# A scan kernel with its image loop rolled up, its layer-norm statistics moved from ACT to POOL, and a second layer's halves spread over two steps

## The chip, the cores and the metric

One core of one Trainium2 chip. The metric is the time on the device in microseconds, median of several runs. PE is TensorE, DVE is VectorE, ACT is ScalarE, POOL is GpSimd and SP is SyncE, which only issues transfers here. All data are float32.

## The reference

Input x has 8 images of 48 x 48 pixels and 256 channels. Two layers, each with a residual:

```python
x = x + ss2d(group_norm(x))        # layer 0
x = x + lif(group_norm(x) @ W.T + b)   # layer 1, over the images as time
```

Layer 0 projects to 512 inner channels and a gate z, applies a 3 x 3 depthwise convolution, makes dt, B and C from it, and runs a selective scan over the 2304 pixels of an image with 16 states:

```python
dA = exp(dt_t[:, :, None] * A)
h  = dA * h + (dtN_t * B_t)[:, None, :] * x_t[:, :, None]
y  = einsum('bdn,bn->bd', h, C_t) + Dskip * x_t
...
y = (y - mu) / sqrt(var + 1e-5) * ln_g + ln_b
y = y * silu(z);  out = y @ W_out + b_out
```

Layer 1 is a leaky integrate-and-fire neuron whose time axis is the image number: v = v + (h - v)/2, a spike where v reaches 1, and v set to 0 there.

## The kernel before

**Tiles.** Each image b (8) is cut into K = 6 chunks k of 8 rows, T = 384 pixels. Channels lie on the 128 partitions, so the 512 inner channels are DC = 4 blocks and a chunk is 4 x 384 = 1536 columns; y lies the other way, pixels on partitions, as 3 tiles of 128 pixels x 512 channels.

**Steps.** Inside a chunk there are NS = 16 steps, one for each state n. The five engines run the same nest of images, chunks and steps, each with its own written order, and meet only at semaphores. In one step: POOL multiplies x by the broadcast row of B (`st`, L602, one step ahead of DVE), and adds the carry of the chunk before to the first column (L609, not in chunk 0 of an image); ACT computes the decay exp(dt*A) in two parts (L734), saves the last column as carry (L751); DVE scans in two parts of 1024 and 512 columns (L1059); PE transposes the 1536 states into `ht` (L1208); DVE adds tiles 0 and 1 times C to y (L1035), and tile 2 goes over ACT (`weighed`, L763) and POOL (`y`, L635), except in steps 8, 10 and 11, where DVE does it (L1045). The slots `st` are three deep.

**Around the steps.** `STEP_GROUPS` and `groups` say which other groups of PE fall into which step and who empties their bank: projections of the next chunk (`xh`, `cv`, `xp`, `dt`), exp and log of dt at step 9 (L780, L782, then POOL's addition L673), gate products `z0` to `z3` at steps 10 and 11, and the output product `wo`. There are two banks, `work`, taken in turn; `bank_turns` counts which group takes which bank, and every group waits until the one before in its bank was emptied.

**Layer norm of the chunk before** is in steps 1 to 3: ACT sums tile 2 (L882), makes the negative mean `ln_nm` (L888), squares with that bias and sums (L894), then `ln_ve` = Ln(sum/D + eps) (L899) and `ln_rs` = Exp(-0.5 ln_ve) (L902); POOL multiplies the two to `ln_nb` (L669); ACT normalises (L908).

**Layer 1** of the image before: chunk kc has two halves h of 128 channels. `L1_SLOTS` puts a chunk kc at slot 1 (k = 2, 3, 4: its halves at steps 1 and 2) or at slot 9 (k = 1, 2, 3). For each half PE makes `l{kc}_{h}`, DVE charges and fires (L1000, L1004), ACT copies the membrane (L855), DVE resets (L1015), which empties the bank. At slot 9 (`BOTH_AT`) both halves are at step 9: charge 0 ahead of the accumulation, then reset 0 and charge 1 at the end of the step, and reset 1 in step 10 behind the scan. Layer 1 is done in images 1 to 7 for the image before; the last one follows at the end.

**The image loop** is written out: `walk` calls `iteration(b, k)` with b a plain number, and every wait is for a constant. `does`, `turn` and `hold` know a second case, b as a register: then all kinds of work are done, the bank turns are a multiple of b plus a constant, and

```python
def hold(name, eng, b):
    if not isinstance(b, int):
        eng.sem_inc(s_hold[name], 1)
```

puts a semaphore increment between a wait and the instruction behind it.

Of the kernel before, what the change touches and what calls it, by code (L numbers as in the profile page):

```python
# [15 lines left out]
P = 128  # L16
# [27 lines left out]
L1_AT = {kc: k for k, taken in L1_SLOTS.items() for kc, _ in taken}  # L44
BOTH_AT = 9
TO_STEP = {1: 4, 9: 13}
# [34 lines left out]

def l1_step(a, h):

    return a if a == BOTH_AT else a + h


def groups(k, s):

    early, late, dve = (list(x) for x in STEP_GROUPS.get(s, ((), (), ())))
    for kc, a in L1_SLOTS.get(k, ()):  # L90
        dve += [(L1, f"l{kc}_{h}") for h in range(CH) if s == l1_step(a, h)]
        if s == TO_STEP[a]:
            early += [(L1, f"to{kc}_0"), (L1, f"to{kc}_1")]
    if k in TIN_CHUNKS and s in TIN_STEPS:
        kc = TIN_CHUNKS[k][TIN_STEPS.index(s)]
        early += [(TIN, f"ti{kc}_0"), (TIN, f"ti{kc}_1")]
    if k == 1:
        dve += {1: [(GN1, "gm1")], 2: [(GN1, "gv1")], 4: [(GN1, "b1")]}.get(s, [])
    if k == 4:
        dve += {10: [(TIN, "gm0")], 11: [(TIN, "gv0")]}.get(s, [])  # L100
    return early, dve, late
# [72 lines left out]
def vssm_lif_kernel(nc, x, w_in, conv_k, w_xproj, w_dt, b_dt, a_log, dskip, w_dtn, b_dtn, ln_g, ln_b,  # L174
                    w_out, b_out, w1, b1, out):
    ctx = ExitStack()
    with ctx:
# [65 lines left out]
        ln_rs = sb("ln_rs", [P, NT])  # L243
        eps = sb("eps", [P, 1])
        ln_nb = sb("ln_nb", [P, NT])
# [126 lines left out]
        def walk(eng, iteration):  # L372

            for k in range(2, K):
                iteration(-1, k)
            for b in range(B):
                for k in range(K):
                    iteration(b, k)
            for k in range(2):
                iteration(B, k)  # L380
# [149 lines left out]
        def _(pool):  # L530
# [3 lines left out]
            g.memset(far[:, :], FAR)  # L534
            g.memset(eps[:, :], LN_EPS)
            g.memset(units[:, 0:1], 0.5)
# [109 lines left out]
            def iteration(b, k):  # L646
# [4 lines left out]
                for s in range(NS):  # L651
# [13 lines left out]
                    if s < Y_LAG and POST in do:  # L665
                        accumulate_last(b, k, NS - Y_LAG + s, 1)
                    if s == Y_LAG + 1 and POST in do:
                        pool.wait_ge(s_lnact, q0 * 5 + 5)
                        g.tensor_tensor(ln_nb[:, :], ln_nm[:, :], ln_rs[:, :], ALU.mult).then_inc(s_lnp, 1)  # L669
# [32 lines left out]
        def _(act):  # L702
# [4 lines left out]
            def iteration(b, k):  # L707
# [166 lines left out]
                for s in range(NS):  # L874
                    early, _, late = groups(k, s)
                    yn = xb[:, :, :].rearrange("p c t -> p (c t)").rearrange("p (m d) -> p m d", m=NT)
                    if s == Y_LAG and post:
# [5 lines left out]
                                     accum_out=ln_sum[:, NTD:NT]).then_inc(s_lnact, 1)  # L883
                        act.wait_ge(s_lnact, q0 * 5 + 1)
                        act.wait_ge(s_y, (q0 + 1) * NS * NTD)
                        need(act, s_lnp, q0)
                        hold("act", act, b)
                        a.activation(ln_nm[:, :], ln_sum[:, :], ACT.Copy, scale=-1.0 / D).then_inc(s_lnact, 1)  # L888
                    if s == Y_LAG + 1 and post:

                        act.wait_ge(s_lnact, q0 * 5 + 2)
                        hold("act", act, b)
# [3 lines left out]
                        last.then_inc(s_lnact, 1)  # L896
                        act.wait_ge(s_lnact, q0 * 5 + 3)
                        hold("act", act, b)
                        a.activation(ln_ve[:, :], ln_ss[:, :], ACT.Ln, scale=1.0 / D, bias=eps[:, :]).then_inc(s_lnact, 1)  # L899
                        act.wait_ge(s_lnact, q0 * 5 + 4)  # L900
                        hold("act", act, b)
                        a.activation(ln_rs[:, :], ln_ve[:, :], ACT.Exp, scale=-0.5).then_inc(s_lnact, 1)  # L902
                    if s == Y_LAG + 2 and post:

                        act.wait_ge(s_lnp, q0 + 1)
                        hold("act", act, b)
# [21 lines left out]
                    for kc, a0_step in (L1_SLOTS.get(k, ()) if L1 in do else ()):  # L928
                        for h in range(CH):
                            if s == l1_step(a0_step, h):  # L930
                                copy_membrane(kc, h)
                    for kind, name in late:
# [17 lines left out]
        def _(dve):  # L950
# [67 lines left out]
            def accumulate(b, k, n, before, m):  # L1018
# [13 lines left out]
                if n == NS - 1:  # L1032
                    need(dve, s_lnact, q * 5 - 3)
                    total = ln_sum[:, m:m + 1]
# [28 lines left out]
            def iteration(b, k):  # L1063
# [7 lines left out]
                for s in range(NS):  # L1071
                    for h in range(2):
                        if main:
                            scan(b, k, s, h)
                        if h == 1 and L1 in do:
                            for kc, a in L1_SLOTS.get(k, ()):
                                if a == BOTH_AT and s == a + 1:
                                    reset(b, k, kc, 1)
                                if a == BOTH_AT and s == a:
                                    charge_and_fire(b, k, kc, 0)  # L1080
                                if a != BOTH_AT and s in (a, a + 1):
                                    charge_and_fire(b, k, kc, s - a)
# [24 lines left out]
                    if L1 in do:  # L1107
                        for kc, a in L1_SLOTS.get(k, ()):
                            if a == BOTH_AT and s == a:
                                reset(b, k, kc, 0)  # L1110
                                charge_and_fire(b, k, kc, 1)
                            if a != BOTH_AT and s in (a, a + 1):
                                reset(b, k, kc, s - a)
# [278 lines left out]
```

## Time and profile before

| | |
|---|---|
| median of 3 runs | 4428.85 us (4428.25 to 4436.42) |
| profiled execution | 4428.25 us, its span 4426.4 us |
| instructions | 64288 |
| busy: DVE / POOL / PE / ACT | 92% / 89% / 81% / 76% |
| chain that ended last | POOL 25%, DVE 24%, issue 19%, PE 18%, ACT 12% |

The span is the time from the first to the last instruction of one execution. Busy counts only instructions that an engine itself carries out; waits, increments and register instructions are the sequencer's and count as idle. Idle time on an engine matters only where another one waits for it.

### The profile page before, as it was taken

What the parts mean: (1) busy time and instruction counts of PE and PEld (TensorE: products, weight loads), DVE (VectorE), ACT (ScalarE), POOL (GpSimd) and SP (SyncE); (2) the same over time, 40 slices, a digit from 0 to 9 for tenths busy, and PEclk for the clock granted to TensorE, in tenths of its full rate; (3) what the DMA queues carried; (4) which work ended last, traced back from release to release, by engine and by line L of the source; (5) the groups of instructions that cost most, each with busy time, mean ns of one, the idle gap of its engine ahead of it and who ended that gap; (6) DMA issues with size and microseconds to landing.
All of it is one profiled execution on the core that took longest, in us unless ns stands there. A gap on an engine that the chain in (4) does not pass through costs nothing.

```text
span 4426.4 us, 64288 instructions
## 1 busy us (share of the span) xinstructions
PE 3602.1 (81%) x20244; PEld 2236.2 (51%) x20244; DVE 4075.7 (92%) x4065; ACT 3355.7 (76%) x5830; POOL 3943.9 (89%) x2518
## 2 busy tenths in 40 slices
PE   6788888888888888888888878887888888878876
PEld 3445445555555555555545555554554555545544
DVE  3999999999999999999999999999999999999995
ACT  3777787777777777777787777877777777878774
POOL 3999999889998899988999889988899888999994
PEclk8899999988999989998999989989999989999987
DMA  4223223232233223322232223322232223222310
GB/s 125 71 82 96 83 61 99 87 96 65 78 93 97 79 61 98 91 82 75 75 100 82 79 72 98 88 75 75 88 98 71 75 76 108 84 61 84 96 54 22
DMA packets 189295, 363.22 MB, mean 82 GB/s; under 512 B 27416, under 2 KB 164120, under 8 KB 188960
## 3 DMA queue, kind: packets, MB, share of 16 engines
q1 hardware_dynamic: 188960, 359.12, 27.7%
q8 instruction: 166, 2.72, 0.3%
q14 instruction: 169, 1.38, 0.1%
HBM read 289.84 MB, written 69.21 MB: 81 GB/s over the span
## 4 chain that ended last, share of the span: by engine, by line
POOL 25%; DVE 24%; issue 19%; PE 18%; ACT 12%; DMA 0%; DVEq 0%; POOLq 0%; ACTq 0%; SPq 0%
POOL st L602 20%; DVE st L1059 17%; PE ht L1208 7%; DVE y L1035 3%; POOL y L635 3%; ACT decay L734 3%; PE work L1279 2%; PE work L1245 1%; ACT weighed L763 1%; PE work L1250 1%; POOL dt L673 1%; PE work L1240 1%; ACT xb L894 1%; PE work L1299 1%; PE work L1181 1%
## 5 line engine op out<-in xcount | busy, mean ns | idle before, releaser
L1059 DVE TENSOR_TENSOR_SCAN st<-decay,st 128x1024 f32<-128x1024 f32 (+1 forms) x1536 | 2730.8, 1778 | 140.7 <-ACT decay L734 71.1
L602 POOL TENSOR_TENSOR st<-xc,bbc 128x1536 f32<-128x1536 f32 x768 | 2653.4, 3455 | 17.8 <-DMA bbc<-brow 12.0
L734 ACT ACTIVATE decay<-dt,neg_a 128x1024 f32<-128x1024 f32 (+1 forms) x1536 | 1360.2, 900 | 454.3 <-DVE st L1059 450.4
L1208 PE MATMUL ht<-ident,st 128*128 128x128 f32 x9216 | 1392.1, 301 | 357.4 <-DVE st L1059 304.4
L1208 PEld LDWEIGHTS ht<-ident,st 128*128 128x128 f32 x9216 | 1147.0, 154 | 706.6 <-DVE st L1059 491.2
L1035 DVE SCALAR_TENSOR_TENSOR y<-ht,ct,y 128x512 f32<-128x512 f32 x1536 | 1119.3, 729 | 63.6 <-PE ht L1208 63.5
L635 POOL TENSOR_TENSOR y<-y,weighed 128x512 f32<-128x512 f32 x624 | 793.0, 1271 | 229.8 <-ACT weighed L763 227.1
L763 ACT ACTIVATE weighed<-ht,ct 128x512 f32<-128x512 f32 x624 | 426.6, 684 | 294.6 <-PE ht L1208 291.0
L1245 PE MATMUL work<-xn,win 128*128 128x384 f32 x768 | 339.8, 586 | 139.9 <-DVE volt L1015 101.4
L1181 PE MATMUL work<-tri,conv_w 96*32 96x384 f32 x4608 | 417.2, 495 | 9.1 <-issue 5.9
L1240 PE MATMUL work<-xn,win 128*128 128x480 f32 x768 | 356.0, 588 | 4.8 <-ACT xn L866 3.2
L1245 PEld LDWEIGHTS work<-xn,win 128*128 128x128 f32 x768 | 161.2, 226 | 262.7 <-DVE volt L1015 123.0
L1279 PE MATMUL work<-xb,wo 128*128 128x384 f32 x768 | 268.3, 493 | 2.0 <-ACT xb L719 1.5
L673 POOL TENSOR_TENSOR dt<-xb,dt 128x1536 f32<-128x1536 f32 x48 | 165.2, 3442 | 100.8 <-ACT dt L782 100.8
L1181 PEld LDWEIGHTS work<-tri,conv_w 96*32 96x32 f32 x4608 | 131.1, 110 | 203.3 <-issue 196.1
L644 POOL TENSOR_TENSOR xb<-xb,y 128x384 f32<-128x384 f32 x192 | 188.4, 1001 | 17.2 <-ACT xb L719 17.0
L1240 PEld LDWEIGHTS work<-xn,win 128*128 128x128 f32 x768 | 143.1, 200 | 114.9 <-issue 95.5
L1286 PEld LDWEIGHTS work<-skip_diag,xc 128*128 128x128 f32 x1152 | 148.9, 192 | 102.6 <-DVE img L1098 70.8
L1262 PE MATMUL work<-xp,wdt 40*128 40x384 f32 x384 | 186.2, 604 | 4.0 <-ACT dt L813 3.2
L1286 PE MATMUL work<-skip_diag,xc 128*128 128x128 f32 x1152 | 155.7, 278 | 38.6 <-DVE img L1098 38.6
L1279 PEld LDWEIGHTS work<-xb,wo 128*128 128x128 f32 x768 | 139.9, 192 | 84.4 <-ACT ot L719 3.6
L609 POOL TENSOR_TENSOR st<-st,cs 128x4 f32<-128x4 f32 x640 | 133.2, 208 | 50.2
(112 smaller groups left out, 3484.7 us busy)
## 6 DMA issues: line engine op xcount, KB each, us to landing
bbc<-brow SPq DMA_DIRECT2D x192, 768.0 KB, 6.1
tri<-rows_of_xh SPq DMA_DIRECT2D x576, 200.0 KB, 3.9
rows_of_xh<-xhp SPq DMA_DIRECT2D x192, 250.0 KB, 2.4
out_dram<-ot SPq DMA_DIRECT2D x43, 384.0 KB, 3.9
xin<-in_x_dram SPq DMA_DIRECT2D x42, 384.0 KB, 3.3
st<-in_x_dram SPq DMA_DIRECT2D x6, 384.0 KB, 5.4
out_dram<-y SPq DMA_DIRECT2D x4, 384.0 KB, 2.5
brow<-xp SPq DMA_DIRECT2D x48, 24.0 KB, 1.5
```

The costliest lines, as they stand in the source:

```text
L602: u = g.tensor_tensor(slot, xc[:, kq % 2, :, :], bbc[:, piece_slot(kq, p), n % PIECE, :].unsqueeze(1).to_broadcast([P, DC, T]), ALU.mult)
L635: g.tensor_tensor(y[:, kq % 2, NTD, :], y[:, kq % 2, NTD, :], weighed[:, n % 2, :], ALU.add).then_inc(s_y2, 1)
L734: a.activation(flat(decay[:, :, :])[:, lo:hi], flat(dt[:, (k + ahead) % 2, :, :])[:, lo:hi], ACT.Exp, scale=neg_a[:, n:n + 1]).then_inc(s_ ...
L763: a.activation(weighed[:, n % 2, :], ht[:, NTD, :], ACT.Copy, scale=ct[:, kq % 2, NTD * NS + n:NTD * NS + n + 1]).then_inc(s_wt, 1)
L1035: v.scalar_tensor_tensor(out=y[:, kq % 2, m, :], in0=ht[:, m, :], scalar=ct[:, kq % 2, m * NS + n:m * NS + n + 1], in1=y[:, kq % 2, m, :], ...
L1059: v.tensor_tensor_scan(state[:, lo:hi], flat(decay[:, :, :])[:, lo:hi], state[:, lo:hi], 0.0 if h == 0 else state[:, lo - 1:lo], ALU.mult, ...
L1181: last = t.matmul(work[g * Q:(g + 1) * Q, i, 0:T].rearrange("p (r w) -> p r w", w=W), conv_w[:, c * NQ + g, dx, :], tri[:, c % 2, g, :, dx ...
L1208: last = t.transpose(ht[:, m, c * P:(c + 1) * P], st[:, j, c, m * P:(m + 1) * P], ident[:, :])
L1240: last = t.matmul(work[:, i, 0:HALO], win[:, h, c * P:(c + 1) * P], xn[:, (kc + 1) % 3, h, :], start=h == 0, stop=h == CH - 1)
L1245: last = t.matmul(work[:, i, 0:T], win[:, h, D + c * P:D + (c + 1) * P], xn[:, xn0, h, W:W + T], start=h == 0, stop=h == CH - 1)
L1279: last = t.matmul(work[:, i, 0:T], wo[:, c, h * P:(h + 1) * P], zs[:, c, :], start=c == 0, stop=c == DC - 1)
L1286: last = t.matmul(work[:, i, c * P:(c + 1) * P], xc[:, par, c, m * P:(m + 1) * P], skip_diag[:, c, :], start=True, stop=True)
```

## The change

Three things. (1) `walk` keeps images -1, 0, 7 and 8 written out and puts images 1 to 6 into one loop over a register b, on every engine; waits in it are for values computed from b. (2) The layer-norm statistics: mean, variance and reciprocal root become three operations of POOL (multiply-add, multiply-add, power), and ACT keeps the sum, the squares and the normalisation. (3) `BOTH_AT` and `l1_step` go: the two halves at slot 9 are at steps 9 and 10, each with its charge behind the second scan part and its reset at the end of the step.

```diff
-BOTH_AT = 9
-def l1_step(a, h):
-    return a if a == BOTH_AT else a + h
...
     for kc, a in L1_SLOTS.get(k, ()):
-        dve += [(L1, f"l{kc}_{h}") for h in range(CH) if s == l1_step(a, h)]
+        if s in (a, a + 1):
+            dve.append((L1, f"l{kc}_{s - a}"))
...
-            for b in range(B):
+            for k in range(K):
+                iteration(0, k)
+            with eng.Fori(1, B - 1, 1) as b:
                 for k in range(K):
                     iteration(b, k)
+            for k in range(K):
+                iteration(B - 1, k)
...
+                    if s == Y_LAG and POST in do:
+                        pool.wait_ge(s_y, (q0 + 1) * NS * NTD)
+                        pool.wait_ge(s_lnact, q0 * 2 + 1)
+                        hold("pool", pool, b)
+                        g.tensor_scalar(ln_nm[:, :], ln_sum[:, :], -1.0 / D, 0.0, ALU.mult, ALU.add).then_inc(s_lnp, 1)
                     if s == Y_LAG + 1 and POST in do:
-                        pool.wait_ge(s_lnact, q0 * 5 + 5)
+                        pool.wait_ge(s_lnact, q0 * 2 + 2)
+                        hold("pool", pool, b)
+                        g.tensor_scalar(ln_ve[:, :], ln_ss[:, :], 1.0 / D, LN_EPS, ALU.mult, ALU.add).then_inc(s_lnp, 1)
+                        pool.wait_ge(s_lnp, q0 * 4 + 2)
+                        g.tensor_tensor(ln_rs[:, :], ln_ve[:, :], half_neg[:, 0:NT], ALU.pow).then_inc(s_lnp, 1)
+                        pool.wait_ge(s_lnp, q0 * 4 + 3)
                         g.tensor_tensor(ln_nb[:, :], ln_nm[:, :], ln_rs[:, :], ALU.mult).then_inc(s_lnp, 1)
...
-                        act.wait_ge(s_lnact, q0 * 5 + 1)
-                        act.wait_ge(s_y, (q0 + 1) * NS * NTD)
-                        need(act, s_lnp, q0)
-                        hold("act", act, b)
-                        a.activation(ln_nm[:, :], ln_sum[:, :], ACT.Copy, scale=-1.0 / D).then_inc(s_lnact, 1)
                     if s == Y_LAG + 1 and post:
-                        act.wait_ge(s_lnact, q0 * 5 + 2)
+                        act.wait_ge(s_lnp, q0 * 4 + 1)
...
-                        a.activation(ln_ve[:, :], ln_ss[:, :], ACT.Ln, scale=1.0 / D, bias=eps[:, :]).then_inc(s_lnact, 1)
...
-                        a.activation(ln_rs[:, :], ln_ve[:, :], ACT.Exp, scale=-0.5).then_inc(s_lnact, 1)
...
-                                if a == BOTH_AT and s == a + 1:
-                                    reset(b, k, kc, 1)
-                                if a == BOTH_AT and s == a:
-                                    charge_and_fire(b, k, kc, 0)
-                                if a != BOTH_AT and s in (a, a + 1):
+                                if s in (a, a + 1):
                                     charge_and_fire(b, k, kc, s - a)
...
-                            if a == BOTH_AT and s == a:
-                                reset(b, k, kc, 0)
-                                charge_and_fire(b, k, kc, 1)
-                            if a != BOTH_AT and s in (a, a + 1):
+                            if s in (a, a + 1):
                                 reset(b, k, kc, s - a)
```

## Rows read from the trace of the kernel before

**Rows 1.** The page, busy us (share of the span) x instructions.

```profile
PE 3602.1 (81%) x20244; PEld 2236.2 (51%) x20244; DVE 4075.7 (92%) x4065; ACT 3355.7 (76%) x5830; POOL 3943.9 (89%) x2518
```

**Rows 2.** Stretches, chunks 0, 2, 5 of image 4: length; PE, PEld, DVE, ACT, POOL busy.

```profile
2222.40:2305.10 82.70, 68.83 (x417) 41.63 (x416) 79.78 (x76) 67.78 (x120) 79.22 (x38) 0.98 0.27 79
...
2396.50:2491.70 95.20, 77.72 (x442) 48.92 (x441) 89.01 (x92) 73.05 (x131) 82.18 (x54) 0.91 0.30 87
...
2678.30:2761.30 83.00, 65.95 (x384) 38.68 (x383) 80.06 (x75) 64.61 (x98) 81.67 (x52) 0.96 0.27 81
```

**Rows 3.** Timeline of POOL, chunk 5 of image 4: start, us, instruction.

```profile
2703.19 3.47 POOL L602 TENSOR_TENSOR st<-xc,bbc 128x1536 f32<-128x1536 f32 x1
2706.74 0.21 POOL L609 TENSOR_TENSOR st<-st,cs 128x4 f32<-128x4 f32 x1
2706.89 1.27 POOL L635 TENSOR_TENSOR y<-y,weighed 128x512 f32<-128x512 f32 x1
2708.12 3.44 POOL L602 TENSOR_TENSOR st<-xc,bbc 128x1536 f32<-128x1536 f32 x1
```

**Rows 4.** The waits, whole span: us in total, times, longest.

```profile
POOL y L635 <- ACT weighed L763: 227.1, 184, 3.8
...
DVE y L1035 <- PE ht L1208: 63.5, 104, 1.6
...
DVE st L1059 <- POOL st L609: 39.2, 43, 2.0
```

**Rows 5.** Groups by line: busy us, mean ns | idle before, releaser.

```profile
L569 POOL TENSOR_TENSOR gn_rs<-gn_ve,half_neg 128x2 f32<-128x2 f32 x16 | 11.3, 708 | 24.9 <-DVE gn_ve L987 24.9
...
L571 POOL TENSOR_TENSOR gn_mr<-gn_mu,gn_rs 128x2 f32<-128x2 f32 x16 | 3.1, 195 | 1.3
...
L669 POOL TENSOR_TENSOR ln_nb<-ln_nm,ln_rs 128x3 f32<-128x3 f32 x48 | 9.3, 193 | 4.0 <-ACT ln_rs L902 4.0
...
L899 ACT ACTIVATE ln_ve<-ln_ss,eps 128x3 f32<-128x3 f32 x48 | 14.2, 297 | 1.6
...
L902 ACT ACTIVATE ln_rs<-ln_ve 128x3 f32<-128x3 f32 x48 | 9.8, 204 | 1.5
```

**Rows 6.** Timeline of POOL, step 2 of chunk 0, image 4.

```profile
2235.87 1.28 POOL L635 TENSOR_TENSOR y<-y,weighed 128x512 f32<-128x512 f32 x1 [1.23 <-ACT weighed L763]
```

**Rows 7.** The chain, order of time: two semaphore instructions of DVE (start, us).

```profile
2015.87 0.02 DVEq L1030
...
2015.97 0.02 DVEq L1056
```

**Rows 8.** L634's semaphore instruction (first and last start), then POOL's timeline there.

```profile
L634 POOLq EVENT_SEMAPHORE  x1: 17/17/17, 2045.0 to 2045.0; - x1
...
2045.04 0.21 POOL L609 TENSOR_TENSOR st<-st,cs 128x4 f32<-128x4 f32 x1
```

**Rows 9.** Timeline of DVE, steps 9 to 11 of chunk 3, image 3.

```profile
2010.78 0.62 DVE L1015 SCALAR_TENSOR_TENSOR volt<-work,units,volt 128x384 f32<-128x384 f32 x1 [1.17 <-ACT volt L855]
2011.31 0.62 DVE L1000 SCALAR_TENSOR_TENSOR work<-work,b1s,volt 128x384 f32<-128x384 f32 x1
2011.96 0.62 DVE L1004 SCALAR_TENSOR_TENSOR ob<-work,units,img 128x384 f32<-128x384 f32 x1
...
2017.45 0.59 DVE L1015 SCALAR_TENSOR_TENSOR volt<-work,units,volt 128x384 f32<-128x384 f32 x1
...
2018.62 2.28 DVE L1059 TENSOR_TENSOR_SCAN st<-decay,st 128x1024 f32<-128x1024 f32 x1
2021.92 0.75 DVE L1035 SCALAR_TENSOR_TENSOR y<-ht,ct,y 128x512 f32<-128x512 f32 x1 [1.02 <-PE ht L1208]
```

**Rows 10.** Transfers: the queue that loads instructions (packets, MB, share); issues of `brow`.

```profile
q8 instruction: 166, 2.72, 0.3%
...
brow<-xp SPq DMA_DIRECT2D x48, 24.0 KB, 1.5
```

**Rows 11.** Timeline of PE, the second z product of the same chunk.

```profile
2018.10 2.93 PE L1245 MATMUL work<-xn,win 128*128 128x384 f32 x4 [4.12 <-DVE volt L1015]
```

More of the change, by code:

```diff
@@ L243, in vssm_lif_kernel @@
         ln_rs = sb("ln_rs", [P, NT])
-        eps = sb("eps", [P, 1])
         ln_nb = sb("ln_nb", [P, NT])
@@ L534, in _ @@
             g.memset(far[:, :], FAR)
-            g.memset(eps[:, :], LN_EPS)
             g.memset(units[:, 0:1], 0.5)
@@ L896, in iteration @@
                         last.then_inc(s_lnact, 1)
-                        act.wait_ge(s_lnact, q0 * 5 + 3)
-                        hold("act", act, b)
-                        a.activation(ln_ve[:, :], ln_ss[:, :], ACT.Ln, scale=1.0 / D, bias=eps[:, :]).then_inc(s_lnact, 1)
-                        act.wait_ge(s_lnact, q0 * 5 + 4)
-                        hold("act", act, b)
-                        a.activation(ln_rs[:, :], ln_ve[:, :], ACT.Exp, scale=-0.5).then_inc(s_lnact, 1)
                     if s == Y_LAG + 2 and post:
-                        act.wait_ge(s_lnp, q0 + 1)
+                        act.wait_ge(s_lnp, q0 * 4 + 4)
                         hold("act", act, b)
@@ L928, in iteration @@
                     for kc, a0_step in (L1_SLOTS.get(k, ()) if L1 in do else ()):
-                        for h in range(CH):
-                            if s == l1_step(a0_step, h):
-                                copy_membrane(kc, h)
+                        if s in (a0_step, a0_step + 1):
+                            copy_membrane(kc, s - a0_step)
                     for kind, name in late:
@@ L1032, in accumulate @@
                 if n == NS - 1:
-                    need(dve, s_lnact, q * 5 - 3)
+                    need(dve, s_lnp, q * 4 - 3)
                     total = ln_sum[:, m:m + 1]
```

## The prediction, on record before the change was run

> **What bounds the kernel now.** I read the page's busy line first, then the stretches between the first scans of neighbouring chunks, then the timelines of DVE, POOL and PE inside them, then the waits. DVE is busy 92% of the span and POOL 89% [rows 1], so the averages name two engines. The stretches of image 4 part them [rows 2]. Chunk 5 lasts 83.0 us, of which POOL works 81.67 and DVE 80.06. Chunk 2 lasts 95.2 us, DVE 89.01, POOL 82.18: it carries the second layer's work on DVE and has 13 us of idle POOL. Chunks 0 and 5 are thus within 2 to 4 us of both engines' work; chunks 1 to 4 belong to DVE and to what it waits for. POOL's own step in chunk 5 is a closed row without idle: product, carry, `y` addition, from 2703.19 to the next product 4.93 us later (1.27 and 0.21 us for the small ones) [rows 3]. DVE has 3 us to spare beside it [rows 2]. The waits say what is left: POOL waits 227 us for ACT's `weighed`, and DVE waits 39 us for POOL's carry addition, 43 times [rows 4]. Those 39 us are where a longer POOL step is felt at once.
>
> The sum is made against the profiled execution, 4428.25 us (span 4426.4 us); the median of the three runs, 4428.85 us, is the same within 0.02%. A change under 0.2% (9 us) can't be told from none.
>
> **Part 1: layer-norm statistics from ACT to POOL, 48 times.** ACT loses L899 (0.30 us), L902 (0.20 us) and L888, an operation of the same small shape as L902: 0.7 us a chunk. POOL gets a multiply-add like L669 (0.19 us) for the mean, one for the variance, and the power. The nearest power is L569, 0.71 us on 2 columns; here it has 3, and I take 0.71. Two waits of POOL for itself come between, 1.3/16 = 0.08 us each as before L571. Together 0.19 + 0.19 + 0.71 + 0.16 = 1.25 us a chunk [rows 5]. Where POOL has idle time at that step it is free: in chunk 0 it stood 1.23 us before the `y` addition, waiting for ACT [rows 6], and ACT's `weighed` now comes 0.5 us sooner because Ln and Exp no longer stand ahead of it. In chunk 5 POOL has nothing to hide it: 8 x 1.25 = 10 us. In chunks 0 to 4 POOL idles 3.5 us (chunk 0) to 13 us (chunk 2) [rows 2]: 0, and 1.25 x 40 = 50 us if that cover were gone. The new waits of POOL are met when it comes to them, as ACT's sum and squares stand ahead of the `weighed` that POOL's `y` addition has just waited for. The new wait of ACT, for the mean, is the one to fear: behind it stand the squares, `weighed` and the next decay, for which DVE waits, and POOL gives the mean only after a product and an addition; 0.6 us of it in every chunk would be 29 us. I take 10 us less 2 for scans that waited for the decay behind Ln and Exp: +8. Bounds: -5 and +30 us.
>
> **Part 2: images 1 to 6 in a loop with a register for b.** Nothing in the trace of before shows a register instruction, so its price is bounded: below by zero, above by the nearest sequencer rows. Two semaphore instructions of DVE in a row stand 0.10 us apart, though each shows 0.02 us [rows 7]. I take 0.10 us a register instruction, and one for each wait whose value depends on b (two is the upper bound: a product and a sum).
> What hides them? A sequencer that runs ahead of its engine. It doesn't get past an unmet wait: POOL's semaphore instruction of L634, whose `weighed` had long been there, ran only as the carry addition L609 before it was released at 2045.04 [rows 8]. So what follows L609 in program order, the two waits of L635, has only L609's own 0.16 us as cover, and those were used up already (L609 at 2706.74, L635 at 2706.89 [rows 3]). Two values x 0.10 us = 0.20 us a step on POOL. The three or four values ahead of the next product lie behind the `y` addition of 1.27 us, those of L609 behind the product of 3.5 us: free. In chunk 0 there is no L609: free. Chunk 5 pays in full: 15 x 0.20 = 3.0 us, 6 images, 18 us. In chunks 1 and 4, where most of the rest of those 39 us fall, I charge 5 steps each: 2 x 5 x 0.20 x 6 = 12 us. POOL: 30 us.
> DVE's waits ahead of scans and accumulations lie behind instructions of 0.65 to 2.3 us: free. Not free are the waits that `hold` keeps apart from their instruction, where DVE waits for itself: L1004 starts 0.65 us after L1000, which takes 0.62 [rows 9], so the wait's value, the standing wait and the increment all show: 0.2 us, 12 times an image, 14 us for six, and 6 us for the held resets and statistics. DVE: 20 us, less if their waits hide them.
> ACT and PE: each evacuation behind the short carry copy and each group of transposes gets a value or two. In chunks 1 to 4, where DVE waits for the states of PE (63.5 us in all [rows 4]), I charge five steps 0.1 us: 4 x 5 x 0.1 x 6 = 12 us. Sum for values: 62 us; bounds 0 and 124.
> Five back edges: each engine jumps to code that it left an image ago. The instruction queue moved 2.72 MB in 166 packets, 16 KB each, and the nearest small transfer, `brow` with 24 KB, lands 1.5 us after its issue [rows 10]. I take 2.5 us an edge, since engines with queued work hide some and those that lose it hand it on: 12 us; bounds 0 and 5 x 8 = 40 us (all engines one after the other).
> The Trainium skill speaks for both ends. "Runtime: NRT & Kernel Launch", section Instruction fetch mechanics, says that code is prefetched in sequence and that a taken branch outside the two pages held must fetch its target first; "Advanced Engine Details and Errata", section Control Flow Timing, prices a compare-and-branch at about 108 ns. By the second alone five edges would be an estimated 0.5 us and the sum 12 us lower; by the first my term stands. No row of before has a loop in it.
>
> **Part 3: the two halves at slot 9 (chunks k = 1, 2, 3) at steps 9 and 10, not both at 9.** No DMA moves and the two work banks are taken in the same order (l0, l1, z0, z1). In chunk 3 of image 3, DVE waits 1.17 us for ACT's membrane copy, resets half 0 at 2010.78, charges half 1 at 2011.31 and resets it at 2017.45 [rows 9]. The charge (1.2 us) moves behind the next scan, the reset behind that and one accumulation. DVE's work is the same and so is the wait of 1.17 us. By adding up the durations the scan of step 11 starts where it did, at 2018.6. But the reset of half 1 now ends at about 2018.7, not at 2018.06, and PE's second z product waits for just that bank: 4.12 us of idle, then 2.93 us from 2018.10 [rows 11]. The transposes of step 10 are queued behind it on PE, and DVE already waits 1.02 us for them at 2021.92 [rows 9]. So 0.6 us x 3 chunks x 7 images = 13 us. Bounds: -27 us, if the 1.2 to 1.3 us of idle at that step went away in all 21, and +25 us if ACT's gate and table loads behind z come late as well.
>
> **The sum.** 4428.25 + 8 + 62 + 12 + 13 = 4523 us.
>
> **Rivals.**
> (a) *The loop is hidden.* If register instructions are fused, or the sequencer has done them before the wait ends, values and edges cost nothing, and 4428 + 8 + 13 = 4449 us; without the 13, 4436, no change by the measure above. For it: DVE's long instructions leave room. Against it: POOL's closed row [rows 3]. The Trainium skill says, "Advanced Engine Details and Errata", Sequencer Loop and Engine Queue Depths, that other instructions are read and queued (8 deep on GpSimd) while one waits. By that rule the sum would be 4461 us; the row of L634 [rows 8] shows the sequencer held, so far.
> (b) *Faster.* One mechanism: the split of step 9 frees ACT and PE, which stood for DVE there, so the 1.17 us wait vanishes, 21 x 1.3 = 27 us, giving about 4401 us. It decides only if the loop costs under 18 us. The wait of rows 9 hangs on ACT's two decays ahead of the copy, which the change doesn't move, and that speaks against it.
> (c) *Sequencers become the bound.* If a value takes four instructions of 0.10 us, POOL gets 0.8 us after each L609, 4.93 + 0.7 = 5.6 us a step: 15 x 0.7 x 6 = 63 us for chunk 5, some 5 us for each of the other five, 150 us, and DVE 4 x 20 = 80: about 4428 + 63 + 150 + 80 + 33 = 4750 us. For it: six waits a step on POOL and eight on DVE. Against it: their values are simple multiples of b.
>
> **Chances.** Forecast (loop costs 30 to 180 us) 0.64; (a) 0.14, half of it within 0.2%; (b) 0.11; (c) 0.11; the rest of "same" is the low end of the forecast, 0.01. The upper bounds add to 4428 + 30 + 124 + 40 + 25 = 4647, and a part of (c) is to be held as well: the range is 4430 to 4680 us and leaves out (b) and most of (c), some 0.2. Faster 0.11, same 0.08, slower 0.81.
>
> **What would show it.** Right: in chunk 5 the distance L609 to L635 grows from 0.15 to about 0.35 us and the chunk from 83 to 87 us; images 1 to 6 are longer by over 10 us while image 0 is longer by under 5; POOL has three more small instructions a chunk, 1.25 us; L1000 to L1004 at 0.85 us; at five places, one image apart, all engines pause about 2.5 us; DVE waits for PE's states at step 11 for 1.6 instead of 1.0 us. Wrong: steps of images 1 to 6 as long as those of before (then values are hidden), DVE's small gaps beside every instruction (then (c)), or a step 9 of chunks 1 to 3 that is shorter by more than step 10 is longer.

## The result and the profile after the change

The changed kernel takes 4500.53 us (median of 4, 4500.12 to 4503.28); the kernel before, on the same chip, took 4428.55. The ratio is 1.0162 with a 95% interval of 1.0144 to 1.0179: slower by 72 us. The forecast was 4523.

The page of the changed kernel, engines' busy time (share of the span) and instructions; then the queue that loads instructions:

```profile
span 4503.0 us, 74479 instructions
PE 3586.6 (80%) x20244; PEld 2240.9 (50%) x20244; DVE 4078.2 (91%) x4065; ACT 3334.3 (74%) x5686; POOL 4010.6 (89%) x2661
...
q8 instruction: 189, 3.10, 0.3%
```

Against [rows 1], DVE does the same work, POOL 67 us more and ACT 21 us less, and the kernel is 72 us longer. These are not the same microseconds: the layer-norm part alone (experiment 1) gives POOL 63 us more work and costs 19. The instruction queue moved 0.38 MB more than in [rows 10]; experiment 1 moves 2.72 MB as before and the loop alone 3.10, so the difference is the loop's.

The same three chunks of image 4 as in [rows 2], their lengths between first scans, then PE, PEld, DVE, ACT, POOL busy, granted clock, DMA share, GB/s:

```profile
2262.51:2345.81 83.30, 66.11 (x396) 40.85 (x397) 79.77 (x75) 66.05 (x115) 77.87 (x40) 0.96 0.26 76
2436.40:2533.30 96.90, 78.70 (x442) 50.23 (x441) 89.10 (x92) 72.70 (x128) 83.67 (x57) 0.91 0.29 84
2724.10:2812.50 88.40, 69.94 (x405) 42.58 (x403) 80.19 (x75) 65.34 (x97) 85.56 (x56) 0.94 0.29 84
```

Chunk 5 grew by 5.4 us, chunk 2 by 1.7, chunk 0 by 0.6. From first scan to first scan, image 0 grew by 7.1 us and images 1 to 6 by 10.5 each on average; image 7 grew by 3.7 from its first scan to its last. Only images 1 to 6 run in the loop, but the others grew too. One image of one profile is a rough measure, though: image 0 lasts 509.2 us in the kernel before and 515.4 in the profile of experiment 2 (the split alone), whose code is the same there.

Step lengths say where (starts of neighbouring scans, mean over images 1 to 6, us):

| chunk, step | before | after |
|---|---|---|
| chunk 5, step 3 | 4.71 | 6.12 |
| chunk 0, step 3 | 4.81 | 5.62 |
| chunk 1, step 4 | 6.84 | 7.78 |
| chunks 2 to 4, step 1 / 2 | 6.54 / 6.38 | 6.80 / 6.76 |
| chunk 3, steps 9 / 10 / 11 | 10.82 / 5.19 / 6.46 | 9.63 / 6.78 / 7.02 |
| chunk 5, step 15 (ends at the back edge) | 5.77 | 9.06 |

Image 6 leaves the loop and takes no back edge; over images 1 to 5 alone the last row is 9.69 us, 3.9 us more per edge.

**Layer norm.** Timeline of the changed kernel, steps 2 to 4 of chunk 5 in image 5: POOL, ACT, DVE.

```profile
3292.36 1.28 POOL L632 TENSOR_TENSOR y<-y,weighed 128x512 f32<-128x512 f32 x1
3293.72 0.20 POOL L672 TENSOR_SCALAR ln_ve<-ln_ss 128x3 f32<-128x3 f32 x1
3294.00 0.87 POOL L674 TENSOR_TENSOR ln_rs<-ln_ve,half_neg 128x3 f32<-128x3 f32 x1
3294.95 0.19 POOL L676 TENSOR_TENSOR ln_nb<-ln_nm,ln_rs 128x3 f32<-128x3 f32 x1
3295.13 3.46 POOL L599 TENSOR_TENSOR st<-xc,bbc 128x1536 f32<-128x1536 f32 x1
3298.66 0.21 POOL L606 TENSOR_TENSOR st<-st,cs 128x4 f32<-128x4 f32 x1
...
3295.26 2.22 ACT L904 ACTIVATE xb<-y,ln_nb,ln_rs 128x512 f32<-128x512 f32 x3 [1.81 <-POOL ln_nb L676]
3297.39 0.67 ACT L770 ACTIVATE weighed<-ht,ct 128x512 f32<-128x512 f32 x1
3297.97 1.71 ACT L741 ACTIVATE decay<-dt,neg_a 128x1024 f32<-128x1024 f32 x2
...
3299.10 2.29 DVE L1054 TENSOR_TENSOR_SCAN st<-decay,st 128x1024 f32<-128x1024 f32 x1 [1.69 <-ACT decay L741]
```

Read it from the bottom: the scan waits 1.69 us for a decay, the decay is queued behind the normalisation, which waited 1.81 us for `ln_nb`. POOL starts the variance only after its `y` addition, then needs 1.4 us until `ln_nb` is there. In the kernel before, neither ACT nor this scan waits at that place. But the row names only what came last. The scan also needs POOL's carry addition (L606), and that ended at 3298.87, just 0.23 us before the scan: POOL's own row had slipped by almost as much as ACT's. Which of the two costs the time is what experiment 7 shows. (This step of image 5 is 6.44 us long; the mean of the six is 6.12.)

**The pace of POOL**, chunk 5 of image 4, against [rows 3]:

```profile
2755.02 3.45 POOL L599 TENSOR_TENSOR st<-xc,bbc 128x1536 f32<-128x1536 f32 x1
2758.55 0.21 POOL L606 TENSOR_TENSOR st<-st,cs 128x4 f32<-128x4 f32 x1
2758.71 1.26 POOL L632 TENSOR_TENSOR y<-y,weighed 128x512 f32<-128x512 f32 x1
2759.94 3.46 POOL L599 TENSOR_TENSOR st<-xc,bbc 128x1536 f32<-128x1536 f32 x1
```

It is unchanged: 0.16 us from carry addition to `y` addition, 4.92 us from product to product.

**The slot-9 halves**, against [rows 9] and [rows 11]: DVE, then PE, steps 10 and 11 of chunk 3, image 3.

```profile
2048.81 0.60 DVE L995 SCALAR_TENSOR_TENSOR work<-work,b1s,volt 128x384 f32<-128x384 f32 x1
2049.65 0.62 DVE L999 SCALAR_TENSOR_TENSOR ob<-work,units,img 128x384 f32<-128x384 f32 x1 [0.24 <-DVE work L995]
2050.19 0.74 DVE L1030 SCALAR_TENSOR_TENSOR y<-ht,ct,y 128x512 f32<-128x512 f32 x1
2051.03 0.62 DVE L1010 SCALAR_TENSOR_TENSOR volt<-work,units,volt 128x384 f32<-128x384 f32 x1
2051.57 2.28 DVE L1054 TENSOR_TENSOR_SCAN st<-decay,st 128x1024 f32<-128x1024 f32 x1
2055.38 0.75 DVE L1030 SCALAR_TENSOR_TENSOR y<-ht,ct,y 128x512 f32<-128x512 f32 x1 [1.54 <-PE ht L1196]
...
2051.70 2.93 PE L1233 MATMUL work<-xn,win 128*128 128x384 f32 x4 [5.78 <-DVE volt L1010]
```

The reset (2051.03) now comes just ahead of the scan of step 11, not an accumulation earlier; PE's z product starts 0.13 us after that scan's start, where it was 0.52 us ahead of it, and DVE waits 1.54 us for the states instead of 1.02. From L995 to L999 there are 0.84 us, where L1000 and L1004 had 0.65.

**The back edge**, from image 3 to 4: ACT, POOL and DVE.

```profile
2261.17 0.60 ACT L726 ACTIVATE y<-work 128x512 f32<-128x512 f32 x1 [3.48 <-issue]
...
2258.77 3.44 POOL L599 TENSOR_TENSOR st<-xc,bbc 128x1536 f32<-128x1536 f32 x1 [0.55 <-issue]
...
2262.51 2.29 DVE L1054 TENSOR_TENSOR_SCAN st<-decay,st 128x1024 f32<-128x1024 f32 x1 [3.67 <-POOL st L599]
```

The branches themselves, each engine's sequencer: duration in ns, smallest, median, largest, then first and last start in us.

```profile
L372 POOLq COMPARE_BRANCH  x6: 40/45/50, 1154.5 to 3910.5; - x6
...
L372 DVEq COMPARE_BRANCH  x6: 59/72/72, 1157.9 to 3913.9; - x6
```

DVE's compare-and-branch of this edge stands at 2258.37 and took 0.07 us; the first instruction of its target stands at 2262.31, 3.94 us later (3.5 to 4.4 us at the five edges). The row names POOL's product as what ended the wait, but that is only the last semaphore event before the scan: the hinted kernel of the fifth experiment starts the same scan while that product is still running.

### The profile page after: what moved, and what is told of

It reads as the page before. It is cut to its first block, busy times and chain, and to the rows that moved or that the text cites. A ratio compares the mean times of both kernels' runs of the same rounds, so it can differ in the third digit from the quotient of the medians.

```text
span 4503.0 us, 74479 instructions
## 1 busy us (share of the span) xinstructions
PE 3586.6 (80%) x20244; PEld 2240.9 (50%) x20244; DVE 4078.2 (91%) x4065; ACT 3334.3 (74%) x5686; POOL 4010.6 (89%) x2661
## 4 chain that ended last, share of the span: by engine, by line
POOL 34%; issue 26%; PE 15%; DVE 15%; ACT 7%; DVEq 1%; POOLq 1%; DMA 0%; ACTq 0%; SPq 0%
POOL st L599 28%; DVE st L1054 11%; PE ht L1196 6%; DVE y L1030 2%; POOL y L632 2%; PE work L1267 2%; ACT decay L741 2%; PE work L1233 2%; PE work L1238 1%; PE work L1228 1%; POOL xb L641 1%; POOL st L606 1%; PE work L1274 1%; ACT L931 1%; PE work L1169 1%
## 5 line engine op out<-in xcount | busy, mean ns | idle before, releaser
L1196 PE MATMUL ht<-ident,st 128*128 128x128 f32 x9216 | 1372.5, 300 | 444.1 <-DVE st L1054 369.0
L1169 PE MATMUL work<-tri,conv_w 96*32 96x384 f32 x4608 | 434.8, 512 | 19.1 <-ACT xc L726 13.1
L606 POOL TENSOR_TENSOR st<-st,cs 128x4 f32<-128x4 f32 x640 | 134.2, 210 | 55.2 <-POOL st L599 9.7
L1250 PE MATMUL work<-xp,wdt 40*128 40x384 f32 x384 | 163.0, 535 | 4.9 <-ACT dt L820 3.6
```

What stands on the lines that cost most here:

```text
L1169: last = t.matmul(work[g * Q:(g + 1) * Q, i, 0:T].rearrange("p (r w) -> p r w", w=W), conv_w[:, c * NQ + g, dx, :], tri[:, c % 2, g, :, dx ...
L1196: last = t.transpose(ht[:, m, c * P:(c + 1) * P], st[:, j, c, m * P:(m + 1) * P], ident[:, :])
```

## The experiments

Each is timed against the kernel before on the same chip; that kernel's median was 4430.05 us (experiments 1 to 4), 4428.89 (5 to 8) and 4430.19 (9 to 12).

**1 to 3. Each part alone, and 4, two of them together.** The edits are hunks of the diff shown ahead: (1) those that touch `ln_`, `eps`, `s_lnact` and `s_lnp`; (2) those with `BOTH_AT` and `l1_step`; (3) this one:

```
-            for b in range(B):
+            for k in range(K):
+                iteration(0, k)
+            with eng.Fori(1, B - 1, 1) as b:
                 for k in range(K):
                     iteration(b, k)
+            for k in range(K):
+                iteration(B - 1, k)
```

> Only the layer-norm statistics go to POOL; no loop, step 9 as before. By the prediction's term: 4428 + 8 = 4436 us, bounds 4423 to 4458. By the theory formed from the trace after (ACT stands at the normalisation until POOL's power is done, and the decay of step 4, for which DVE waits, is queued behind it; image 0, which is in no loop, was 7.0 us longer): 8 x 5 to 7 = 40 to 56 us, 4468 to 4484 us, with step 4 of chunk 5 longer by over 1 us.

> Only the two halves of slot 9 go to steps 9 and 10. By the prediction's term: 4428 + 13 = 4441 us. Rival b (it frees ACT and PE): 4401 us. Rival that it is neutral: within 4 us of 4428.

> Only the loop over images 1 to 6. By the prediction's terms: 62 for the values and 12 for the edges, 4502 us. By the theory formed from the trace after (DVE idle 3.7 us at each of five back edges, values hidden: POOL's step in chunk 5 stayed 4.91 us): 4428 + 18 to 22 = 4446 to 4450 us.

> The whole change but the loop. If the parts add up it is the changed kernel, 4500.5, less what the loop alone costs: by the prediction's terms 4449 us, by the other theory (loop 18 to 22 us) 4478 to 4483 us.

| part | measured, us | ratio [interval] | minus before |
|---|---|---|---|
| layer norm (1) | 4448.71 | 1.0042 [1.0029, 1.0056] | +19 |
| split (2) | 4449.10 | 1.0045 [1.0031, 1.0058] | +19 |
| loop (3) | 4468.30 | 1.0080 [1.0066, 1.0093] | +38 |
| layer norm and split (4) | 4471.62 | 1.0094 [1.0078, 1.0109] | +42 |

The parts add up to 76 us, the whole measured 72: all three cost time, and they are nearly independent; each interval is some 6 us to either side. Of what was expected, (1) lies inside the prediction's bounds (4423 to 4458), and the 4468 to 4484 us formed from the trace missed: they took the 7.1 us of image 0 for layer norm alone. (2) is 8 us above 4441, and both of its rivals are out. (3) lies between its two expectations and met neither: 4502 is too high, 4446 to 4450 too low. (4) too lies between its two.

In (1), in images 1 to 7, steps 2 and 3 of chunk 5 are longer by 1.34 us together, those of chunk 0 by 0.36, and step 4 of chunk 1 by 0.79. In image 0 steps 2 to 4 of chunks 1 to 5 are 4.5 us longer. Together that is 7 x 2.49 + 4.5 = 22 us, inside the interval of the 19. Not all of it runs over ACT. In (1) ACT waits for `ln_nb` in 20 of 48 chunks, in images 1 to 7 only in chunks 0 and 5 (and once behind the last). In chunk 1 it is POOL that comes late: behind the layer norm follow a product, a carry and a `y` addition, then the group norm and the second layer's weights, the next product and its carry addition, without idle, and the scan of step 5 waits for that. DVE there in image 3, first before, then in (1):

```profile
1792.29 2.29 DVE L1059 TENSOR_TENSOR_SCAN st<-decay,st 128x1024 f32<-128x1024 f32 x1 [1.97 <-POOL st L609]
...
1802.84 2.29 DVE L1056 TENSOR_TENSOR_SCAN st<-decay,st 128x1024 f32<-128x1024 f32 x1 [2.74 <-POOL st L607]
```

In (2) steps 9 to 11 of chunk 3 are 9.43, 6.38 and 6.97, in (3) steps 1 and 2 of chunks 2 to 4 and the last of chunk 5 (9.13 us) have the lengths of the whole change. In (2) chunk 4, which has nothing of slot 9, is also 1.4 us longer; so it is in experiment 6 (1.5 us), which leaves slot 9 as it was, so this need not be the split's.

**5. The loop alone, its back edge hinted.**

```
-            with eng.Fori(1, B - 1, 1) as b:
+            with nc.Fori(1, B - 1, 1, engines=OrderedEngineSet([eng.engine]), hint_back_edge=True) as b:
```

> The loop alone, with a prefetch hint for each engine's back edge. If the 38 us of the loop alone (4468 us) hold 17 to 20 us of five stalled back edges, this gives 4448 to 4452 us and no pause of 3 to 4 us at the edges; if the edges are cheap and the waits' values cost the 38 us, 4465 us or more.

Measured: 4448.37 us, 1.0041 [1.0029, 1.0053], 17 us less than experiment 3 by the ratios, 20 by the medians. The last step of chunk 5 fell from 9.13 to 6.26 us, which is 17 us over the six images. Timeline of DVE and POOL there:

```profile
2237.12 2.29 DVE L1064 TENSOR_TENSOR_SCAN st<-decay,st 128x1024 f32<-128x1024 f32 x1 [0.34 <-issue]
...
2236.12 3.46 POOL L607 TENSOR_TENSOR st<-xc,bbc 128x1536 f32<-128x1536 f32 x1
```

DVE's branch stands at 2236.31 and the first instruction of its target at 2236.85: 0.54 us, not 3.94. So 17 to 20 us are the fetch of code at the five edges, 3 to 4 us each. By the steps the edges cost 20 us in experiment 3 (4.0 each) and 3 us here (0.56 each). The rest of the loop's 38 us, some 16 to 18, is not at the edges.

**6. The standing waits without the loop**: `hold` increments always, in all images, and every wait stays a constant.

```
-            if not isinstance(b, int):
-                eng.sem_inc(s_hold[name], 1)
+            eng.sem_inc(s_hold[name], 1)
```

> No loop and no registers: the kernel before with the increment between wait and instruction that the loop body has, in all images. If the standing waits cost the rest of the loop (some 18 us in six images), 8 images give +15 to +25 us, 4445 to 4455 us, with steps 1 and 2 of chunks 2 to 4 longer by 0.2 to 0.4 us; if the register values do, under +6 us.

Measured: 4456.46 us, 1.0067 [1.0053, 1.0082], +28 over all images, a little above what was expected. Six of the eight would be 21 us, and 24 if it is layer 1 alone, which runs in seven. DVE in steps 1 and 2 of chunk 3, image 3:

```profile
1972.70 0.60 DVE L999 SCALAR_TENSOR_TENSOR work<-work,b1s,volt 128x384 f32<-128x384 f32 x1
1973.45 0.62 DVE L1003 SCALAR_TENSOR_TENSOR ob<-work,units,img 128x384 f32<-128x384 f32 x1
1973.98 0.74 DVE L1034 SCALAR_TENSOR_TENSOR y<-ht,ct,y 128x512 f32<-128x512 f32 x1
1974.82 0.62 DVE L1014 SCALAR_TENSOR_TENSOR volt<-work,units,volt 128x384 f32<-128x384 f32 x1
```

From L999 to L1003 0.75 us (before 0.63 to 0.66), from L1034 to L1014 0.84 (before 0.66). Steps 1 and 2 of chunks 2 to 4 are 6.78 and 6.70 us, nearly as with registers (6.81 and 6.76 in experiment 3). So a wait parted from its instruction by an increment costs 0.1 to 0.2 us on DVE. The 1047 increments stand on ACT (367), DVE (376), SP (200) and POOL (104), and the run prices them together: 21 us in six images against the 16 to 18 of the loop off its edges. Nothing is left that the register values would have to account for, within the 6 us or so of both intervals.

**7. Layer-norm part, ACT's normalisation of step 3 behind that step's `weighed`, decay and carry.**

```
-                    if s == Y_LAG + 2 and post:
-                        act.wait_ge(s_lnp, q0 * 4 + 4)
...
                     for kind, name in early:
...
                         save_carry(s)
...
+                    if s == Y_LAG + 2 and post:
+                        act.wait_ge(s_lnp, q0 * 4 + 4)
...
                     for kind, name in late:
                         if kind in do:
```

> Layer-norm statistics on POOL, and ACT's normalisation of step 3 put behind the decay and carry of step 4 instead of ahead of them. If the 19 us of the move come from the decay queued behind ACT's wait for POOL, they shrink to 0 to 8 us, 4430 to 4438 us; if they are POOL's added work, 4445 us or more.

Measured: 4571.84 us, 1.0320 [1.0306, 1.0334]: the expectation missed by far. The waits, us in total, times, longest:

```profile
PE work L1270 <- ACT xb L927: 203.6, 48, 9.5
DVE y L1032 <- PE ht L1205: 195.1, 141, 4.1
```

Normalised pixels come too late for PE, which has the transposes of the states queued behind that product in every chunk; DVE's wait for states went from 63.5 to 195 us. So the normalisation can't be moved a place down: step 4 grew by 1.2 to 3.6 us in every chunk, and step 5 of chunk 1 by 2.9 (the mean granted clock of TensorE was 0.893 here and 0.915 in experiment 1; what that adds was not separated). The total therefore says nothing of the mechanism, but step 3 of chunk 5 does. Image 4 there: ACT, POOL, DVE.

```profile
2777.64 1.12 ACT L742 ACTIVATE decay<-dt,neg_a 128x1024 f32<-128x1024 f32 x1 [0.30 <-DVE st L1056]
...
2777.46 0.19 POOL L677 TENSOR_TENSOR ln_nb<-ln_nm,ln_rs 128x3 f32<-128x3 f32 x1
2777.62 3.44 POOL L600 TENSOR_TENSOR st<-xc,bbc 128x1536 f32<-128x1536 f32 x1
2781.13 0.21 POOL L607 TENSOR_TENSOR st<-st,cs 128x4 f32<-128x4 f32 x1
...
2781.44 2.29 DVE L1056 TENSOR_TENSOR_SCAN st<-decay,st 128x1024 f32<-128x1024 f32 x1 [1.36 <-POOL st L607]
```

The decay is there 2.7 us ahead of the scan, and the scan still waits 1.36 us, now for POOL's carry addition. The step is 6.13 us on average, against 4.71 before and 6.32 in experiment 1. So in chunk 5 POOL's own longer row costs 1.4 us, and the decay behind ACT's wait adds 0.2 at most. Chunk 0 divides evenly: its step 3, 4.81 us before and 5.55 in experiment 1, is 5.20 here, with the scan waiting 0.45 us for POOL's product.

**8. Split, with z1 a step later.**

```
-    10: ([], [(POST, "z0"), (POST, "z1")], []),
-    11: ([], [(POST, "z2"), (POST, "z3")], []),
+    10: ([], [(POST, "z0")], []),
+    11: ([], [(POST, "z1"), (POST, "z2"), (POST, "z3")], []),
```

(POOL's gate 1 moves from step 11 to 12.)

> The split of slot 9 with the second z product at step 11, behind the transposes of step 10 (and its gate at step 12). If the 19 us of the split are the transposes queued behind that product, 4428 to 4438 us, and DVE's wait for the states at step 11 goes from 1.4 us to near none; if they come from elsewhere, 4445 us or more.

Measured: 4534.50 us, 1.0237 [1.0223, 1.0251], 85 us more than the split alone. Step 11 did fall to 5.33 us in chunks 1 to 3 and DVE's wait in it is gone, so that wait is z1's (in the kernel before too, where it was 1.02 us); but three z products now stand ahead of the next transposes, step 12 grew to 8.1 us and more, in all six chunks. PE there, and DVE's wait:

```profile
2068.95 4.89 PE L1232 MATMUL work<-xn,win 128*128 128x384 f32 x8
2074.41 1.56 PE L1232 MATMUL work<-xn,win 128*128 128x384 f32 x4 [0.56 <-ACT xb L714]
...
2076.44 0.75 DVE L1029 SCALAR_TENSOR_TENSOR y<-ht,ct,y 128x512 f32<-128x512 f32 x1 [1.24 <-PE ht L1195]
```

**9. Layer-norm part, the power replaced.**

```
-                        g.tensor_tensor(ln_rs[:, :], ln_ve[:, :], half_neg[:, 0:NT], ALU.pow).then_inc(s_lnp, 1)
+                        g.tensor_tensor(ln_rs[:, :], ln_ve[:, :], half_neg[:, 0:NT], ALU.mult).then_inc(s_lnp, 1)
```

> The layer-norm part alone, with POOL's power (0.86 us on 3 columns) replaced by a multiplication of the same operands, so the reciprocal root is left out of the output and only the time is read. Theory: the part's 19 us come from the chain in front of ACT's normalisation (variance, power, product on POOL), behind which the decay of step 4 is queued. A multiplication of that shape should take about 0.2 us, so each of the 48 chunks gets some 0.65 us of the 1.8 us wait back where it counts: 4448.7 falls to about 4435 us (4430 to 4440), and step 3 of chunk 5 from 6.32 to about 5.6 us. Rival: the cost lies in POOL's other added operations and waits, or in the mean; then it stays within 5 us of 4448.7 and step 3 of chunk 5 at 6.2 or more.

The kernel leaves the reciprocal root out of the output. Measured: 4436.06 us (11 runs), 1.0008 [0.9999, 1.0017]. 13 of the 19 us are gone. Groups by line, ACT's normalisation and POOL's power, first in experiment 1, then, in the second fence, here:

```profile
L905 ACT ACTIVATE xb<-y,ln_nb,ln_rs 128x512 f32<-128x512 f32 x144 | 106.6, 807 | 26.6 <-POOL ln_nb L677 25.7
...
L675 POOL TENSOR_TENSOR ln_rs<-ln_ve,half_neg 128x3 f32<-128x3 f32 x48 | 41.5, 865 | 4.0
```

With the multiplication:

```profile
L905 ACT ACTIVATE xb<-y,ln_nb,ln_rs 128x512 f32<-128x512 f32 x144 | 106.7, 808 | 12.2 <-POOL ln_nb L677 12.2
...
L675 POOL TENSOR_TENSOR ln_rs<-ln_ve,half_neg 128x3 f32<-128x3 f32 x48 | 9.4, 195 | 4.0
```

0.67 us less per power, and ACT's wait halves from 25.7 to 12.2 us, 0.67 in each of its 20 times; step 3 of chunk 5 fell from 6.32 to 5.69 us. Step 4 of chunk 1, where ACT doesn't wait, fell as well, from 7.63 to 6.97. A shorter power shortens POOL's row and ACT's wait alike, so this run shows that the power's length is most of the cost, and not by which of the two ways.

**10. Variance and power on POOL, the mean's scaling left on ACT.** 

```
+                        g.tensor_scalar(ln_ve[:, :], ln_ss[:, :], 1.0 / D, LN_EPS, ALU.mult, ALU.add).then_inc(s_lnp, 1)
...
+                        g.tensor_tensor(ln_rs[:, :], ln_ve[:, :], half_neg[:, 0:NT], ALU.pow).then_inc(s_lnp, 1)
...
                         a.activation(ln_nm[:, :], ln_sum[:, :], ACT.Copy, scale=-1.0 / D).then_inc(s_lnact, 1)
...
-                        a.activation(ln_ve[:, :], ln_ss[:, :], ACT.Ln, scale=1.0 / D, bias=eps[:, :]).then_inc(s_lnact, 1)
...
-                        a.activation(ln_rs[:, :], ln_ve[:, :], ACT.Exp, scale=-0.5).then_inc(s_lnact, 1)
```

> Half of the layer-norm part: the variance and the power on POOL, the mean's scaling left on ACT as before. Theory (the power's latency is the cost, the mean's wait is not): the same 19 us as the whole part, 4445 to 4452 us. Rival, the prediction's own fear (ACT waits for POOL's mean with squares, weighed and decay behind it): 4430 to 4438 us, since that wait is gone.

Measured: 4451.28 us, 1.0044 [1.0030, 1.0058]: the same as experiment 1 within the intervals. The mean's move shows no cost. In the changed kernel ACT waited 0.8 us in all for POOL's `ln_nm`.

**11. The whole change, back edge hinted** (the edit of experiment 5).

> The whole change with the loop's back edge hinted, so that its target is fetched ahead. If the 20 us that the hint took off the loop alone are independent of the other parts: 4500.5 - 20 = 4480 us (4474 to 4487), last step of chunk 5 at about 6.3 us instead of 9.06. Rival: the pauses at the back edges are partly slack in the whole change (other waits take their place): 4490 us or more.

Measured: 4488.84 us, 1.0128 [1.0112, 1.0143], less than the whole change by 12 us by the medians and 15 by the ratios. The last step of chunk 5 is 6.25 us as expected, 2.81 less, 17 us over the six images. The median lies between the two expectations; with intervals of 6 us to either side, this gain and that of experiment 5 can't be told apart.

**12. The opposite of the split: slot 1 joined too.** 

```
-BOTH_AT = 9
+BOTH_AT = (1, 9)
...
-    return a if a == BOTH_AT else a + h
+    return a if a in BOTH_AT else a + h
```

(and `in` for `==` at its other uses.)

> The opposite of the split: before, with the two halves of slot 1 (chunks 2 and 3) also served at one step, not at two. If the cost of the split is a second bank's reset that comes late in a step with POOL and PE behind it, joining slot 1 saves up to 0.6 us in each of 14 chunks, about 8 us: 4421 us (4415 to 4428). Rival: at step 1 DVE isn't waiting for z or copies at all, so joining only lengthens step 1 as much as it shortens step 2: 4427 to 4433 us; or the second half's reset moves against the transposes of step 2 and it is slower, 4435 to 4445 us.

(There are three chunks with slot 1, k = 2, 3, 4, so 21 places, not 14.) Measured: 4475.26 us, 1.0107 [1.0091, 1.0123]: slower by 45, and by 30 more than the worst that was expected. Steps 1, 2 and 3 of chunk 3 went from 6.53, 6.38 and 4.67 us to 7.74, 6.07 and 5.94. The second reset now ends in step 2, and the product for which PE waits stands ahead of the transposes of step 3. DVE and PE in step 3:

```profile
1979.52 0.60 DVE L1015 SCALAR_TENSOR_TENSOR volt<-work,units,volt 128x384 f32<-128x384 f32 x1
...
1984.57 0.75 DVE L1035 SCALAR_TENSOR_TENSOR y<-ht,ct,y 128x512 f32<-128x512 f32 x1 [1.00 <-PE ht L1208]
...
1980.17 3.33 PE L1181 MATMUL work<-tri,conv_w 96*32 96x384 f32 x24 [2.54 <-DVE volt L1015]
```

Joining is no good in itself, nor is splitting: by these rows, what counts at either slot is which product of PE needs the bank that the last reset empties, and how soon transposes follow it. For slot 9 experiment 8 bears this out; for slot 1 it is read from the trace and not tested. None of these kernels is faster than the one before.

## Why the prediction came out as it did

The sum of 4523 us was 22 us above the measured 4500.5. The sign was right, and all three parts of the change cost time, as forecast. The sizes were off in both directions: far too much for values and holds, too little for the other three terms.

| term | predicted | measured | from |
|---|---|---|---|
| layer norm | +8 | +19 | 1 |
| values and holds | +62 | +16 to 24 | 3, 5, 6 |
| five back edges | +12 | +20 by the steps; the hint gave back 17 to 20, and 12 to 15 in the whole change | 3, 5, 11 |
| split of slot 9 | +13 | +19 | 2 |

- **Layer norm: mis-sized, 8 against 19.** For chunk 5 the prediction was right, in size and in mechanism: it priced POOL's time at 1.25 us, POOL took 0.20 + 0.86 + 0.20 us and two waits of 0.08, steps 2 and 3 grew by 1.34, and experiment 7 shows POOL's own row to be what holds the scan. The step that failed is "In chunks 0 to 4 POOL idles 3.5 us (chunk 0) to 13 us (chunk 2) [rows 2]: 0". That idle time is a sum over a chunk, and it is not at the steps that matter. In images 1 to 7 chunk 1 paid 0.79 us, because POOL's row runs on without idle to a carry addition that DVE waits for; chunk 0 paid 0.36 us: 0.74 at step 3, half of it over ACT, which stands at `ln_nb` 0.82 us with the decay queued behind, less 0.38 at step 2. In image 0, which has no layer-1 work, every chunk from 1 to 5 paid 0.4 to 1.4 us. The prediction feared the chain over ACT, but for the mean; there the run says 0.8 us in all. The gain of 2 us that it took for Ln and Exp was too small: step 2 of chunks 0 and 5 is 0.38 and 0.28 us shorter, 5 us in seven images, and the figures above are net of it. The part took the term 11 us up, inside its bound of +30. The power's price, taken from 2 columns [rows 5], was 0.71; 3 columns take 0.86.
- **Values on POOL, 30 us: wrong.** The forecast was 0.35 us from carry to `y` addition and chunk 5 at 87 us. The distance is 0.16. Chunk 5 is at 87.4 us, but that is luck: 1.1 us of the growth are layer norm and 3.3 the back edge. The step that failed is "what follows L609 in program order, the two waits of L635, has only L609's own 0.16 us as cover, and those were used up already". Between the product's end (2758.47) and the `y` addition (2758.71) POOL runs two register instructions, at 2758.52 and 2758.63, 0.03 and 0.04 us long, the first still ahead of the carry addition's start (2758.55). In the kernel before two semaphore instructions stood in the same two places (2706.70 and 2706.83), so the register instructions came in their stead and not on top of them. Over the whole trace it is the same: 13,416 register instructions came in and 3,335 semaphore instructions went. That the sequencer was held by the wait for the product [rows 8] is borne out, as both register instructions come behind the product's end. On the price of values rival (a) was right.
- **Holds on DVE, 20 us: about right.** L995 to L999 is 0.84 us, as forecast at 0.85. Steps 1 and 2 of chunks 2 to 4 make 10 to 12 us in six images; experiment 6 gives 21 to 24 for all engines. The wait and the increment make it, though, not the value.
- **ACT and PE, 12 us**: experiment 6 leaves nothing that would have to be put down to their values.
- **Back edges: right in kind, low in size.** The forecast pause was 2.5 us on all engines; the step grows by 3.9 us at each edge. DVE (3.94 us from branch to target) and ACT (3.48 us idle) pay it, POOL lost only 0.55. The Trainium skill ("Runtime: NRT & Kernel Launch", Instruction fetch mechanics) says that a taken branch outside the pages held must fetch its target first, and the trace agrees: DVE's branch record is 0.07 us long and its target starts 3.94 us later, 0.54 us with the hint. The Trainium skill ("Advanced Engine Details and Errata", Control Flow Timing) gives about 108 ns for a compare-and-branch. The trace agrees where nothing has to be fetched: at the loop's exit, where the branch isn't taken, DVE's next instruction starts 0.10 us after it (3913.91 and 3914.01). At a taken edge that is the smallest part of the 3.94.
- **Split: right in mechanism.** In the split alone steps 9 and 10 of chunks 1 to 3 cancel (-1.21 and +1.19 us on average), as the prediction had added up, and step 11 grew by 0.71 where 0.6 was forecast: 14 us over 21 places against 13. In chunk 3 of image 3 DVE's wait for states at step 11 went from 1.02 to 1.54 us in the changed kernel, 1.39 in the split alone, where 1.6 was forecast, and experiment 8 shows the wait vanish with z1 out of the way. The other 5 us of the 19 have no cause shown. One sign the prediction had named as showing it wrong did appear: in chunks 1 and 3 of the split alone, and in chunk 1 of the changed kernel, step 9 is shorter by 0.1 to 0.3 us more than step 10 is longer. It was a poor sign, since the loss is in step 11, which it left out. Rival (b) asked for the wait of 1.17 us at step 9 to vanish. Over the 21 places DVE's waits for the membrane copy are 14.2 us before, 12.4 in the split alone and 14.0 in the changed kernel.
- **Images 1 to 6 by over 10 us, image 0 by under 5**: 10.5 us, but 7.1 for image 0. In steps 2 to 4, where the layer norm acts, that image grew by 4.2; the rest is within what it swings by between profiles of the same code.

So the total was 22 us off and not over 40 by luck in part: 38 to 46 us too many for values and holds were set against 11, 8 and 6 too few elsewhere.

## What to carry to other kernels

When a small piece of work moves to another engine, count that engine's idle time between the new work and the next thing another engine waits for, not over a whole stage: POOL idled 3.5 us and more in chunks that still paid. Ask also what is queued behind the instruction that needs the result. And when a wait names one engine, look how far behind it the scan's other input was; here it was 0.2 us. A pair that reads as harmless in source (a wait, then an increment ahead of the instruction) costs 0.1 to 0.2 us each on an engine without slack, while waits for register values can cost nothing that shows, so time the pattern with constants before you blame the registers. A hand-timed order around a shared bank has to be re-read product by product: joining and splitting both lost here, at different slots.

## What the runs showed of the hardware

- A taken back edge costs each engine its own fetch: DVE 3.94 us from branch to target (3.5 to 4.4 at the five edges), ACT idle 3.48 us, though the branch record on DVE, ACT and POOL is 0.04 to 0.07 us long. With a hint ahead of it DVE takes 0.54 us. POOL's branch stands at 2254.97 and its target at 2258.61, 3.64 us later, but POOL lost only 0.55 us, since a product and an addition ran meanwhile.
- POOL's power takes 0.71 us on 2 columns and 0.86 on 3, a multiplication of the same 3 columns 0.20.
- Register arithmetic is in the trace (13,416 instructions, most of them 0.03 to 0.05 us long, against 3,335 fewer semaphore instructions) and cost no time that could be told from none.
- A scan whose last input was POOL's carry addition started 0.10 us after that addition's end (2781.13 + 0.21 to 2781.44 in experiment 7).
